# Attention sublayers: a column-by-column copy of the queries, another split of the emptying, later one-hot copies and a later scaling

### What does this kernel compute?

```python
qkv = x @ qkv_w.T + qkv_b            # x is layer-normed, (16, 14, 14, 192)
attn = einsum('bqd,bkd->bqk', q * scale, k)
r_q = q.reshape(b * nh, h, w, hd)
rel_h = einsum('bhwc,hkc->bhwk', r_q, Rh)   # one table per image row h
rel_w = einsum('bhwc,wkc->bhwk', r_q, Rw)   # one table per image column w
attn = softmax(attn + rel_h[..., :, None] + rel_w[..., None, :])
out = attn @ v;  return out @ proj_w.T + proj_b
```

### What does the change do?

For the first two blocks of queries and keys (`m` of 0 and 1) the engine that empties a `qk` fill writes it a second time, ordered by column, into the slots `qa[:, 0]` and `qa[:, 2]`, which the pairs of that chunk don't hold yet; the column tables read these in one run of 112 elements. In the first chunk all eight `xT` fills are emptied by ScalarE. GpSimd's copies of the one-hots wait for the last norm of the first chunk. The scaling of the sixth pair of the first chunk moves from the table fills of the second to behind the row maxima of its steps 1, 3, 5 and 7.

```diff
--- before.py
+++ after.py
@@ -281,7 +281,8 @@
     reads |= {4 * DUOS: 3 * DUOS - 1, NF - DUOS: 4 * DUOS - 1}
     EARLY = 3 * DUOS
     FROM = STEPS - EARLY + 2
-    by = [["dve" if n % 2 or c and n < EARLY else "act" for n in range(NF)] for c in range(NCH)]
+    TURNS = 2 * DUOS
+    by = [["dve" if (n % 2 and (c or n >= TURNS)) or c and n < EARLY else "act" for n in range(NF)] for c in range(NCH)]
 
     def emptied_by(e, c, n):
 
@@ -353,6 +354,10 @@
             p, i = divmod(s, CHUNK)
             return p, i, (c * PAIRS + p) % BUFS
 
+        def across(m, g):
+
+            return qa[:, 2 * m].rearrange("p (w i h) -> p i h w", w=GRID, i=CHUNK)[:, 2 * g:2 * g + 2]
+
         def empty(eng, name, c, n):
 
             kind, a, b = fills[n]
@@ -368,7 +373,10 @@
             if kind == "xT":
                 put(xT[:, b, a * DUO:(a + 1) * DUO], src[0:KC, 0:DUO]).then_inc(done, 1)
             elif kind == "qk":
-                put(qk[:, a, b * DUO:(b + 1) * DUO], src[:, 0:DUO], chip.qkb[:, a:a + 1]).then_inc(done, 1)
+                ins = put(qk[:, a, b * DUO:(b + 1) * DUO], src[:, 0:DUO], chip.qkb[:, a:a + 1])
+                if a < 2:
+                    ins = put(across(a, b), src[:, 0:DUO].rearrange("p (i h w) -> p i h w", i=2, h=GRID), chip.qkb[:, a:a + 1])
+                ins.then_inc(done, 1)
             else:
                 at, count = LINES[b]
                 for r in ([a] if kind == "lines" else [0, 1]):
@@ -442,6 +450,7 @@
             inverse_deviation(chip, pool, var, s_var, s_rstd)
             if layer == 0:
                 pool.wait_ge(chip.later, chip.all_later)
+            pool.wait_ge(s_xn, DUOS)
             for b in range(BUFS):
                 pool.tensor_copy(ka[:, b].rearrange("p (i k) -> p i k", i=CHUNK),
                                  chip.onehot[:].unsqueeze(1).broadcast_to([P, CHUNK, HW])).then_inc(s_onehot, 1)
@@ -567,14 +576,14 @@
                             scale(c - 1, PAIRS - 2, (n - EARLY) // 2)
                         if c and n == EARLY + 2 * DUOS + 1:
                             invert(c - 1, PAIRS - 1)
-                        if c and n >= slots_01 and (n - slots_01) // 2 < DUOS:
-                            scale(c - 1, PAIRS - 1, (n - slots_01) // 2)
                 if c == 0 and layer == 0:
                     dve.wait_ge(chip.later, chip.all_later)
                 for s in range(AHEAD):
                     row_max(c, s)
                     if s < CHUNK:
                         values(c, s)
+                    if c and s % 2 and s // 2 < DUOS:
+                        scale(c - 1, PAIRS - 1, s // 2)
                 if c:
                     for jj in range(CHUNK):
                         k = side(c, "o", jj)
@@ -649,12 +658,13 @@
                     q = qk[:, int(kind == "both")].rearrange("p (i h w) -> p i h w", i=CHUNK, h=GRID)
                     for g in range(count):
                         to = slice(g * CHUNK * GRID, (g + 1) * CHUNK * GRID)
+                        column = qa[:, 2 * int(kind == "both"), (at + g) * CHUNK * GRID:(at + g + 1) * CHUNK * GRID]
                         if kind == "lines":
-                            rhs = q[:, :, at + g, :] if a == 0 else q[:, :, :, at + g]
+                            rhs = q[:, :, at + g, :] if a == 0 else column
                             ins = pe.matmul(dst[:, to], chip.rel8[:, a, at + g], rhs, start=True, stop=True)
                         else:
                             pe.matmul(dst[0:SLOT, to], chip.rel4[:, 0, at + g], q[:, :, at + g, :], start=True, stop=True)
-                            ins = pe.matmul(dst[SLOT:, to], chip.rel4[:, 1, at + g], q[:, :, :, at + g], start=True, stop=True)
+                            ins = pe.matmul(dst[SLOT:, to], chip.rel4[:, 1, at + g], column, start=True, stop=True)
                 ins.then_inc(s_fill, 1)
 
             def scores(c, s):
```

### What did one profiled run look like?

How to read it: one execution, slowest core, us unless ns; L and a number is a source line. 1 busy time by engine, 2 the same in 40 slices (tenths; PEclk the granted TensorE clock), 3 DMA queues, 4 the chain that set the end, 5 groups by cost and what they waited for, 6 DMA issues and landing times. The chain is left out here.

```text
span 2393.2 us, 48146 instructions
## 1 busy us (share of the span) xinstructions
PE 2047.1 (86%) x17661; PEld 1737.5 (73%) x17662; DVE 1053.8 (44%) x2434; ACT 790.3 (33%) x1414; POOL 715.3 (30%) x1020
## 2 busy tenths in 40 slices
PE   6999985997696988999985999983999986699993
PEld 4777773996475986767763899972776865599993
DVE  4654545222554334645556222216564546522223
ACT  1341432443112321440431444434252241133334
POOL 3242323342101003232432344432243141334442
PEclk9999995999796998999985999995999996699997
DMA  4222207112004002212325211112323125111114
GB/s 125 47 46 46 47 20 219 32 39 63 19 0 150 18 3 41 36 32 46 55 61 176 89 39 39 38 43 70 50 49 54 22 46 172 55 40 39 39 39 135
DMA packets 64312, 142.38 MB, mean 59 GB/s; under 512 B 23957, under 2 KB 48393, under 8 KB 62888
## 3 DMA queue, kind: packets, MB, share of 16 engines
q0 software_dynamic: 36448, 75.22, 13.9%
q1 hardware_dynamic: 27720, 65.17, 9.0%
HBM read 83.92 MB, written 25.07 MB: 46 GB/s over the span
## 5 line engine op out<-in xcount | busy, mean ns | idle before, releaser
L1303 PE MATMUL pH_f<-xT_f,own_f 96*128 96x128 f32 (+3 forms) x3840 | 489.1, 284 | 2.2 <-DVE xT_f L1380 2.2
L1303 PEld LDWEIGHTS pH_f<-xT_f,own_f 96*128 96x128 f32 (+1 forms) x3840 | 472.9, 194 | 3.8 <-DVE xT_f L1380 3.8
L521 DVE TENSOR_REDUCE nm_a<-banks_a 98x2 f32<-98x392 f32 x576 | 298.7, 560 | 171.2 <-PE banks_a L670 171.0
L1313 PE MATMUL pY_f<-w,hT_f 128*128 (+1 forms) x2112 | 370.5, 326 | 3.3 <-DVE y_f L1392 2.3
L1313 PEld LDWEIGHTS pY_f<-w,hT_f 128*128 128x128 f32 (+1 forms) x2112 | 340.4, 186 | 4.5 <-issue 4.5
L466 ACT ACTIVATE pr_a<-banks_a 98x784 f32<-98x784 f32 x288 | 235.5, 819 | 278.9 <-PE banks_a L713 178.0
L1352 ACT ACTIVATE hT_f<-pH_f 128x384 f32<-128x384 f32 (+1 forms) x336 | 165.3, 492 | 477.1 <-PE pH_f L1303 477.1
L1269 POOL DMA_INDIRECT expert_rows_out<-y_f,dst x144 | 142.2, 987 | 432.0 <-DVE y_f L1392 423.2
L670 PE MATMUL banks_a<-ka_a,qa_a 48*98 48x196 f32 x2304 | 253.0, 337 | 13.3 <-DVE nm_a L521 12.2
L697 PE MATMUL banks_a<-qa_a,ka_a 49*98 49x196 f32 x2304 | 228.5, 333 | 5.2 <-ACT pr_a L466 3.9
L670 PEld LDWEIGHTS banks_a<-ka_a,qa_a 48*98 48x98 f32 x2304 | 178.1, 161 | 66.1 <-DVE nm_a L521 50.3
(11 more groups left out here) (213 smaller groups left out, 2306.3 us busy)
## 6 DMA issues: line engine op xcount, KB each, us to landing
w<-in_L_w_dram SPq DMA_DIRECT2D x6, 4608.0 KB
qa_a<-bias_a POOLq DMA_DIRECT2D x144, 98.0 KB
got_f<-expert_rows_out SPq DMA_DIRECT2D x40, 294.0 KB
qa_a<-qk_a POOLq DMA_DIRECT2D x72, 98.0 KB
ka_a<-qk_a POOLq DMA_DIRECT2D x72, 98.0 KB
expert_rows_in<-xn POOLq DMA_DIRECT2D x12, 588.0 KB, 29.4
inv_a<-inverses POOLq DMA_DIRECT2D x132, 52.1 KB, 2.1
rel<-in_L_rel_dram SPq DMA_DIRECT2D x3, 1792.0 KB
```

The costliest lines, as they stand in the source:

```text
L521: dve.tensor_reduce(nm[:, g % 2, hh, j], banks[0:T, score_bank(u, hh), 0:DUO].rearrange("p (t k) -> p t k", t=2), AX.X, ALU.max, negate=Tr ...
L1303: ins = pe.matmul(pH[:, k % 2, g, j * rows:(j + 1) * rows], own[0:kk, k % 2, kt, f:f + P], xT[0:kk, k % 2, kt], start=kt == 0, stop=kt == 1)
L1313: ins = pe.matmul(pY[:, t * C:(t + 1) * C], hT[:, k % 2, j, t * r:(t + 1) * r], w2[:, bass.ds(e * (KF * C) + j * C, C)], start=j == 0, sto ...
```

### How long did it take before?

| | |
|---|---|
| median of 3 runs | 2412.1 us |
| all runs | 2414.44, 2390.64, 2412.1 us |
| profiled execution | 2395.0 us, span 2393.2 us, granted TensorE clock 0.909 |
| busy | PE 2047.1 us (86%), DVE 1053.8 us (44%), ACT 790.3 us (33%), POOL 715.3 us (30%) |

### What was expected?

The fills ahead of the first scores were taken as the bound. Per layer 2 + 7.4 + 1.6 - 1 = 10 us, 30 us for three, from 2412.1 to 2382 us, stated as 2380 us, between 2354 and 2402 us.

### Faster or slower?

Change in run time: +1.5%.

The changed kernel takes 2446.88 us (median of 4 runs, 2424.41 to 2447.21), the kernel before 2413.11 us (median of 4, 2390.64 to 2414.44): ratio 1.0152, 95% interval 1.0103 to 1.0201. It is slower, where 2380 us was forecast. The ratios given with the experiments leave out the executions more than 1.5% above the fastest of their kernel (six of ten with the one wait filled, four of ten with the scaling put back, one of ten with the slots sent first), so a ratio need not be that of the two medians.

The account below looks back on a forecast made before the run.

Parts of the forecast that it names:

- what is saved there should reach the end, six times: Up to the first scores: fills wait only for each other's emptying, so savings reach the end in two chunks, three layers.
- The column tables: Column products ahead of the scores: reading queries in one run saves about 1.7 us of 5.4 us in each chunk.
- The mixed tables: Last tables before the scores, 6.0 us: emptying becomes the limit, 2.0 us saved in each chunk.
- The turned rows: First chunk only: with ScalarE emptying, the transposes follow VectorE's norms, saving about 2 us.
- the later one-hot copies: First chunk: the one-hots should barely move, since the norms end about when they start now.
- The scaling of the sixth pair: Second chunk: the move removes TensorE's 1.61 us wait for VectorE, saving 1.6 us; later scalings fit beside row maxima.
- The second copies of the queries and keys: Query and key fills: 48 copies, some 0.6 us each, mostly hidden; 0.5 us a chunk left exposed.
- The strongest rival: Fills: all 48 second copies lie open, 29 us, slot transfers take the tables' gain; about 2425 us; chance of slower 0.04.
- The expected 30 us: Whole kernel: 10 us saved in each layer, 30 us over three layers.

### Why was the prediction wrong?

The main cause of the measured outcome: the change ended the fills (the matmuls ahead of the scores) of the second chunk before the transfers into the slots (the buffers `qa` and `ka`, which the scores read) had landed. TensorE stood still for 2.8 to 4.0 us there, and its granted clock then stayed at 0.50 (1.2 of 2.4 GHz) for about 42 us of dense scoring. Each such fall made a chunk's scores some 20 us longer (108.7 to 128.6, 109.1 to 128.6, 110.3 to 130.6 us). In the profiled execution the clock also fell in layer 2's first chunk, behind a wait of 1.5 us (94.0 to 114.1 us); in the other two first chunks, behind waits of 0.5 and 0.6 us, it did not. That is 80 us lost, against 27 us that the shorter way to the scores gave.

That it is the wait was shown from both sides. The kernel before, with nothing but a wait of 3.0 us put ahead of these scores, went to 2463.94 us in its one execution, and its scores to 127.6 to 129.9 us, in layer 0 at clock 0.51 over their first 41 us. The changed kernel with six matmuls that nobody reads in the wait, or with the slots sent ahead of the inverses, had scores of 109 to 110 us in all second chunks, at clock 1.00. Their medians were 2419.36 and 2384.25 us, against 2446.88 us for the changed kernel. The second of them is faster than the kernel before (ratio 0.9915, 0.9869 to 0.996). With the wait of the first chunk filled as well, layer 2's first chunk came back to 93.8 us and the median to 2388.27 us (ratio to the kernel before 0.993, 0.9891 to 0.9969). That the shorter fills or the moved scalings themselves cost the time is ruled out for the second chunks by the same runs, since both were in them.

The place of the stop counts, not its length alone. The kernel before stopped for 1.6 to 1.7 us among the queries of each second chunk, and its clock fell there too, but for 3.4 us only, while fills followed (0.50 from 202.3 to 205.7 us in layer 0). A wait of like length, 1.5 us, ahead of the scores of layer 2's first chunk in the changed kernel cost 20 us. The kernel with the wait alone shows both in one chunk: 0.50 from 202.0 to 205.1 us in the fills, and again from 211.9 to 252.8 us in the scores behind the wait. What in the two kinds of work makes this difference is not shown.

The Trainium skill, on the page "TensorE: Matmul & The Clock Gate", section "HAM oscillation — how this bites in real kernels", describes a kernel whose waits for DMA let TensorE's clock fall, so that the work behind each wait starts at the lower rate. The trace agrees on the fall (0.50 behind a wait of 3.76 us for a DMA).

Step by step:

- The prediction held that the fills wait only for each other's emptying and that nothing else bounds the time up to the first scores, so that "what is saved there should reach the end, six times". This is the step that failed, twice over. The fills are not alone in front of the scores: GpSimd sends the slots, in the second chunk only after it has stored and spread the inverses of the first (from 194.63 us on, where the last column fill was emptied at 191.6 us). So layer 0's second chunk came only 0.5 us sooner to its scores, though its fills ended 4.3 us sooner, both counted from its first turned rows. And the time behind the saved stretch was taken as fixed, where it hung on the clock: 80 us were lost there. In the prediction's sum both, the wait for the slots and the clock behind it, stood at nothing.
- The column tables: 1.7 us was expected for the fourteen column products, and they went from 5.4 to 3.6 us. The mixed tables (those of the last four heads) went from 6.0 to 3.9 us, from the start of the first product to the end of the last: 2.1 us, where 2.0 us was expected.
- The turned rows, all copied by ScalarE: about 2 us expected; 2.0 us in layer 0. But in layers 2 and 3 the way to the scores became 9.4 and 9.6 us shorter, against 4.0 us in layer 0. The prediction said that the later one-hot copies would barely move, from layer 0 alone. In layer 2 before, the norms took 11.51 us, with GpSimd's copies in the middle of them; with the copies behind them 4.73 us. Before, then after:

```profile
896.74 11.51 DVE L510 TENSOR_SCALAR xn_a<-res,mean,rstd 98x192 f32<-98x192 f32 x16 [1.24 <-POOL rstd L255]
...
901.39 4.46 POOL L446 COPY ka_a<-onehot 128x1568 f32<-128x1568 f32 x3
```

```profile
906.02 4.73 DVE L519 TENSOR_SCALAR xn_a<-res,mean,rstd 98x192 f32<-98x192 f32 x16 [1.24 <-POOL rstd L255]
...
910.86 4.36 POOL L455 COPY ka_a<-onehot 128x1568 f32<-128x1568 f32 x3
```

- The scaling of the sixth pair: its move took away the stop of 1.61 us among the queries, as expected. With the scaling put back in its old place TensorE stopped 2.40 us there and 0.43 us at the slots in layer 0, and the time was not to be told from the kernel before (ratio 0.9958, 0.9904 to 1.0012). So in layer 0 the wait for the slots was 3.8 us only with the scaling moved on top of the shorter fills; the move without the shorter fills was not run.
- The second copies of the queries and keys: 0.6 us each was assumed, 0.86 to 0.91 us measured. In the first chunk of layer 0 the queries and keys took 13.8 us from first to last matmul, 13.4 before, and TensorE then stopped 0.57 us for such a copy in the row products: about 1 us, where 0.5 us was allowed for.
- The strongest rival that the prediction named was that these copies hold the banks, 29 us, while transfers into the slots take up the tables' gain. Its price of 2425 us is 2430 us by its own terms (2412.1 + 28.8 - 3 x 3.6). It had the transfers right as a limit, but priced them as a gain lost, not as a wait that takes the clock down; and the copies cost far less than it said.

The expected 30 us and the 27 us by which the way to the scores became shorter are close, but by luck: 6.8 us each in layers 2 and 3 came with the move of the one-hot copies, for which nothing was counted, and about 13 us of waits for the slots (0.5 to 4.0 us in six chunks) took part of the rest back. The sign came out wrong by the clock behind those waits.

One thing stays open: with the scaling put back, the clock fell in the middle of the scores of two second chunks with no wait over 0.7 us beside it. What brought it down there wasn't found.

### What carries over to other kernels?

When a stretch on TensorE is shortened, look for the next thing that its successor needs, and by when it lands: a bound that the longer stretch had hidden turns into a wait, here of up to 4 us. Price that wait by the granted clock of the stage behind it, not by its own length; here 3 to 4 us of standing still ahead of the scores cost 20 us more, where a stop of 1.6 us among the fills was followed by 3.4 us at the lower clock. Issuing the needed transfers ahead of those that can wait (the slots ahead of the inverses) gave the time back, with no work added.

### What did the runs show of the hardware?

TensorE's clock, once down ahead of the scores, stayed at 0.50 (1.2 GHz) through 42 us in which the engine was busy for 41.59 us; that a dense stretch can run so long at the lower level was not expected. In the kernel before, a fall among the fills lasted 3.4 us.

VectorE's norms of 98x192 elements took 370 ns in the median. In layer 2 of the kernel before, the three that overlap a copy of 128x1568 elements by GpSimd took 1.54 to 1.55 us each; sixteen took 11.51 us, and 4.73 us once the copies came behind them. Two more, of 1.43 and 1.67 us, lie ahead of the first copy in the trace; they too went with the move, and why they were slow is not shown. The Trainium skill, page "GPSIMD Engine Reference", section "1. Specifications", says that GpSimd shares its SBUF interfaces with VectorE, which touches VectorE's instructions that run in a two-port mode or have two SBUF inputs. The trace agrees that the two engines hinder each other (1.54 us beside a copy, 0.37 us without); whether the norms are of these kinds no run here shows.

A copy from PSUM of 128x392 elements that writes with a stride of 112 elements took 0.86 us on VectorE and 0.91 us on ScalarE, where the same copy in one run took 0.63 and 0.59 us.
